# Graph network: attention with float32 scores in row halves, a lower bound made on ScalarE, and ones multiplied with sums of two weight tiles

**Profiler page.** How to read it: one execution, slowest core, us unless ns; L and a number is a source line. 1 busy time by engine, 2 the same in 40 slices (tenths; PEclk the granted TensorE clock), 3 DMA queues, 4 the chain that set the end, 5 groups by cost and what they waited for, 6 DMA issues and landing times. The chain is left out here.

```text
span 6427.5 us, 176716 instructions
## 1 busy us (share of the span) xinstructions
PE 5591.4 (87%) x42237; PEld 3845.4 (60%) x42238; DVE 4221.4 (66%) x13361; ACT 2377.1 (37%) x4971; POOL 3078.4 (48%) x3217
## 2 busy tenths in 40 slices
PE   0599999999999939999999999995786999995978
PEld 0466666666666636666666666664763333334968
DVE  5577777777777757777777777776227666665131
ACT  0244444444444414444444444442013444441000
POOL 0477777777777727777777777772000000000000
PEclk9899999999999959999999999997877999996979
DMA  1344444444444424444444444441841322223947
GB/s 48 83 106 106 108 108 109 109 108 107 108 108 109 110 49 106 108 109 110 108 109 109 109 108 108 109 107 35 323 167 53 97 86 86 91 79 125 365 195 306
DMA packets 706052, 768.37 MB, mean 120 GB/s; under 512 B 375941, under 2 KB 628909, under 8 KB 680885
## 3 DMA queue, kind: packets, MB, share of 16 engines
q1 hardware_dynamic: 584087, 583.69, 30.2%
q0 software_dynamic: 102400, 105.06, 8.9%
q10 hardware_dynamic: 19488, 78.68, 3.2%
HBM read 678.14 MB, written 88.81 MB: 119 GB/s over the span
## 5 line engine op out<-in xcount | busy, mean ns | idle before, releaser
L686 POOL DMA_INDIRECT gat_rows<-rows_scr,gat_idx x3200 | 3065.9, 958 | 1244.5 <-issue 1031.9
L733 DVE TENSOR_SCALAR adj_hot_key<-adj_iota_key,adj_winbase,adj_key 128x392 bf16<-128x392 int16 x2416 | 948.9, 393 | 0.0
L936 PE MATMUL gat_sps<-gat_relu,gat_att 128*128 128x256 f32 x3200 | 906.7, 406 | 0.0
L832 ACT ACTIVATE gat_weightsT<-gat_tps 128x512 f32<-128x512 f32 x800 | 477.7, 597 | 1153.8 <-PE gat_tps L946 1143.9
L818 ACT ACTIVATE gat_weights<-gat_masked,gat_newtop 128x512 f32<-128x512 f32 x800 | 577.4, 722 | 868.6 <-DVE gat_newtop L786 688.3
L894 PE MATMUL gat_counts<-adj_hot_key,adj_hot_lo 128*128 128x392 bf16 x2416 | 726.0, 334 | 154.2 <-DVE adj_hot_key L733 57.4
L732 DVE TENSOR_SCALAR adj_hot_lo<-adj_iota_lo,adj_low 128x128 bf16<-128x128 int16 x2416 | 665.9, 276 | 213.4 <-issue 186.0
L953 PE MATMUL gat_aps<-gat_rows,gat_weightsT 128*128 128x65 f32 x6400 | 803.3, 268 | 0.0
L953 PEld LDWEIGHTS gat_aps<-gat_rows,gat_weightsT 128*128 128x128 f32 x6400 | 777.6, 192 | 0.0
L936 PEld LDWEIGHTS gat_sps<-gat_relu,gat_att 128*128 128x128 f32 x3200 | 543.1, 189 | 179.4 <-issue 137.5
L921 PE MATMUL gat_mps<-gat_ea,gat_we 128*128 128x256 f32 x1600 | 525.0, 410 | 138.4 <-DMA gat_xr<-xr_scr 95.7
(11 more groups left out here) (312 smaller groups left out, 6919.3 us busy)
## 6 DMA issues: line engine op xcount, KB each, us to landing
gcn_sum_adj<-adj_scr SPq DMA_DIRECT2D x98, 1568.0 KB, 8.5
gat_dstb<-dst_scr SPq DMA_DIRECT2D x800, 128.0 KB
gat_ea<-in_ea SPq DMA_DIRECT2D x800, 128.0 KB
gin_sum_adj<-adj_scr SPq DMA_DIRECT2D x49, 1568.0 KB, 8.5
adj_scr<-adj_tiles ACTq DMA_DIRECT2D x48, 1568.0 KB
at_adj<-adj_scr SPq DMA_DIRECT2D x84, 896.0 KB
gat_rows<-rows_scr,gat_idx POOLq DMA_INDIRECT x3200
gat_xr<-xr_scr SPq DMA_DIRECT2D x1600, 24.0 KB
```

What stands on the lines that cost most here:

```text
L686: pool.indirect_dma_start(rows[:, u, c, 0:ROW], None, rows_d, bass.IndirectOffsetOnAxis(ap=idx[:, u, c:c + 1], axis=0)).then_inc(s_g[u], 16)
L733: dve.tensor_scalar(plan.hot_key[:, slot, :], plan.iota_key[:], plan.winbase[:, bass.ds(w, 1)], plan.key[:, bass.ds(c, 1)], ALU.add, ALU.i ...
L936: last = pe.matmul(sps[j][:, h * (GE // 2):(h + 1) * (GE // 2)], att[:, h, :], relu[:, j, :], start=True, stop=True)
```

**Timings so far.**

| what | before |
|---|---|
| time, median of 3 (lowest to highest) | 6457.6 us (6454.27 to 6459.28) |
| time of the profiled execution | 6429.31 us |
| its span | 6427.5 us |
| PE busy, whole span | 5591.4 us (87%) |
| DVE busy, whole span | 4221.4 us (66%) |
| ACT busy, whole span | 2377.1 us (37%) |
| first and last start of a score matmul (L1396) | 4914.8 and 5791.2 us |

**Computes.**

```python
def _L2_gnn_ref(x, edge_index, qk_w, qk_b, v_w, v_b, o_w, o_b, ln_g, ln_b):
    qk = x @ qk_w.T + qk_b            # queries and keys are the same, [6250, 64]
    v = x @ v_w.T + v_b
    src, dst = edge_index             # 200000 edges
    scores = jnp.sum(qk[dst] * qk[src], axis=-1) / math.sqrt(v.shape[-1])
    scores = jnp.clip(scores, -5.0, 5.0)
    seg_max = jax.ops.segment_max(scores, dst, num_segments=n)
    e = jnp.exp(scores - seg_max[dst])
    attn = e / jax.ops.segment_sum(e, dst, num_segments=n)[dst]
    out = jax.ops.segment_sum(attn[:, None] * v[src], dst, num_segments=n)
    ...
```

**Change tried.**

- The queries/keys are made already turned, in a phase of its own (`keys_and_values`), in float32 and twice: in partitions 0 to 63 and again in 64 to 127. Splitting and turning in the attention phase are gone.
- A score tile is one float32 matmul of 64 rows; even key tiles use rows 0 to 63 of PE, odd ones rows 64 to 127. The 512 query columns are copied into a buffer of their own by a DMA per group.
- For three key tiles of four ACT runs two operations, Relu(s/8 + 5) and then Exp(r - 5), which is the lower bound; DVE then does the upper bound and the multiplication in one `scalar_tensor_tensor`. The fourth tile stays as before: one Exp on ACT, clip and multiply on DVE.
- DVE adds the weights of two neighbouring key tiles (`at_two`, 8 buffers), and PE multiplies ones with these sums, four of them after every second quad, in place of eight single tiles.

```diff
@@ -1292,7 +1292,84 @@
 
 
 @phase
-def attention(nc, k, adj_d, qkv, out, ident, identb, ones):
+def keys_and_values(nc, k, h, w_d, keys, values, ident):
+
+    s_w, s_one, s_turned, s_ht, s_keys, s_vals, s_kout, s_vout = (
+        k.sem("kv_" + x) for x in ("w", "one", "turned", "ht", "keys", "values", "keys_out", "values_out"))
+    groups = tile_groups()
+    last = len(groups) - 1
+    with ExitStack() as own:
+        wk = k.sb("kv_wk", [D + 1, 2, D], F32, own)
+        wv = k.sb("kv_wv", [D + 1, D], F32, own)
+        ht = k.sb("kv_ht", [D + 1, 2, TG * P], F32, own)
+        turned = [k.ps(f"kv_tp{j}", [P, TG * P], F32, own) for j in range(2)]
+        kp = [k.ps(f"kv_kp{j}", [P, TG * P], F32, own) for j in range(2)]
+        vp = [k.ps(f"kv_vp{j}", [P, 512], F32, own) for j in range(2)]
+        block = own.enter_context(nc.Block())
+
...
+            def apply(g):
+                a, z = groups[g]
+                n = (z - a) * P
+                pe.wait_ge(s_ht, g + 1)
+                if g >= 2:
+                    pe.wait_ge(s_kout, g - 1)
+                    pe.wait_ge(s_vout, g - 1)
+                    pe.nop(nofuse=True)
+                pe.matmul(kp[g % 2][:, 0:n], wk[:].rearrange("p a f -> p (a f)"), ht[:, g % 2, 0:n],
+                          start=True, stop=True).then_inc(s_keys, 1)
+                for t in range(a, z):
+                    op = pe.matmul(vp[g % 2][:, (t - a) * D:(t - a + 1) * D], ht[:, g % 2, (t - a) * P:(t - a + 1) * P],
+                                   wv[:], start=True, stop=True)
+                op.then_inc(s_vals, 1)
+
...
+@phase
+def attention(nc, k, adj_d, keys, values, out, ident, ones):
 
     GT = 4
     GROUPS = NT // GT
@@ -1305,51 +1382,25 @@
     NQD = len(quads)
     END = NT - 1
     AHEAD = 64
+    PAIRS = NT // 2
+    LOWS = END // Q * (Q - 1)
     LOW, HIGH = float(np.exp(-5.0)), float(np.exp(5.0))
 
-    s_set, s_tr, s_copied = k.sem("at_set"), [k.sem(f"at_turned{j}") for j in range(2)], [k.sem(f"at_copied{j}") for j in range(2)]
+    s_set, s_ask = k.sem("at_set"), [k.sem(f"at_ask{j}") for j in range(2)]
     s_in = [k.sem(f"at_in{j}") for j in range(SLOTS_IN)]
+    s_low, s_late, s_sum = k.sem("at_low"), k.sem("at_late"), k.sem("at_sum")
     s_score, s_exp, s_clip, s_weight, s_quad, s_evac, s_fold, s_out = (
         k.sem("at_" + n) for n in ("score", "exp", "clipped", "weight", "quad", "evac", "folded", "out"))
     with ExitStack() as own:
-        sides = k.sb("at_sides", [P, NT, 5, P], BF16, own)
         fold = k.sb("at_fold", [P, D], F32, own)
         pick = k.sb("at_pick", [P, 1], F32, own)
-        with ExitStack() as prep:
-            split = k.sb("at_split", [P, NT, 3, D], BF16, prep)
-            turned = [k.ps(f"at_turned{j}", [P, 5, P], BF16, prep) for j in range(4)]
-            block = prep.enter_context(nc.Block())
-
-            @block.vector
-            def _(dve):
-                split3(dve, qkv[:, :, 0:D], lambda j: split[:, :, j, :], out[:])
-                dve.tensor_tensor(fold[:], ident[:, 0:D], ident[:, D:P], ALU.add)
-                dve.tensor_reduce(pick[:], ident[:].rearrange("p (a b) -> p a b", b=32)[:, :, 0], AX.X, ALU.add)
-                dve.drain().then_inc(s_set, 1)
-                for t in range(0, NT, 2):
-                    dve.wait_ge(s_tr[0], t // 2 + 1)
-                    dve.tensor_copy(sides[:, t, :, :], turned[t % 4][:]).then_inc(s_copied[0], 1)
-
-            @block.scalar
-            def _(act):
-                for t in range(1, NT, 2):
-                    act.wait_ge(s_tr[1], t // 2 + 1)
-                    act.activation(sides[:, t, :, :], turned[t % 4][:], ACT.Copy).then_inc(s_copied[1], 1)
-
-            @block.tensor
-            def _(pe):
-                pe.wait_ge(s_set, 1)
-                for t in range(NT):
-                    if t >= 4:
-                        pe.wait_ge(s_copied[t % 2], t // 2 - 1)
-                    for c, pair in enumerate(((0, 1), (2, 0), (0, 0), (1, 1), (0, 2))):
-                        for half, part in enumerate(pair):
-                            last = pe.transpose(turned[t % 4][half * D:half * D + D, c, :], split[:, t, part, :], identb[:])
-                    last.then_inc(s_tr[t % 2], 1)
-
+        five = k.sb("at_five", [P, 1], F32, own)
+        minus = k.sb("at_minus", [P, 1], F32, own)
+        ask = k.sb("at_ask", [P, 2, GT, P], F32, own)
         adj = k.sb("at_adj", [P, SLOTS_IN, GT, PIECE * P], BF16, own)
         ex = k.sb("at_ex", [P, 5, GT * P], F32, own)
         wt = k.sb("at_wt", [P, 9, GT * P], F32, own)
+        two = k.sb("at_two", [P, 8, GT * P], F32, own)
         sums = k.sb("at_sums", [P, GT * P], F32, own)
         dens = k.sb("at_dens", [P, GT * P], F32, own)
         den = k.sb("at_den", [P, 2, GT], F32, own)
@@ -1366,6 +1417,18 @@
 
             return g * NT + (c + 1 + AHEAD)
 
+        def lows_of(g, c):
+
+            return g * LOWS + ((c // Q * (Q - 1) + c % Q if c >= 0 else c + 1) + 1 + FREE)
+
+        def directs_of(g, q):
+
+            return g * NQD + (q + 1 + FREE)
+
+        def sums_of(g, pair):
+
+            return g * PAIRS + (pair + 1 + FREE)
+
         def quads_of(g, j):
 
             return g * NQD + (j + 1 + FREE)
@@ -1379,23 +1442,41 @@
                     sp.dma_start(adj[:, p % SLOTS_IN, 0:tiles, :],
                                  adj_d[bass.ds(g * GT, tiles), :, p * PIECE * P:(p + 1) * PIECE * P].rearrange("a p f -> p a f")
                                  ).then_inc(s_in[p % SLOTS_IN], 16)
-            with sp.Fori(0, GROUPS) as g:
-                group(g, GT)
+            def ask_next(g, slot):
+                sp.wait_ge(s_score, (g - 1) * NT)
+                sp.nop(nofuse=True)
+                sp.dma_start(ask[:, slot, :, :], keys[:, bass.ds(g * GT, GT), :]).then_inc(s_ask[slot], 16)
+
+            for slot in range(2):
+                sp.dma_start(ask[:, slot, :, :], keys[:, slot * GT:slot * GT + GT, :]).then_inc(s_ask[slot], 16)
+            group(0, GT)
+            with sp.Fori(0, GROUPS // 2 - 1) as i:
+                ask_next(i * 2 + 2, 0)
+                group(i * 2 + 1, GT)
+                ask_next(i * 2 + 3, 1)
+                group(i * 2 + 2, GT)
+            sp.wait_ge(s_score, (GROUPS - 1) * NT)
+            sp.dma_start(ask[:, 0, 0:LAST, :], keys[:, GROUPS * GT:NT, :]).then_inc(s_ask[0], 16)
+            group(GROUPS - 1, GT)
             group(GROUPS, LAST)
 
         @block.tensor
         def _(pe):
             pe.sem_inc(s_quad, FREE)
-
-            def scores(g, j, tiles):
+            pe.wait_ge(s_set, 1)
+
+            def scores(g, j, tiles, odd):
                 for c in range(*quads[j]):
-                    before = g * NT + (c - 3 if c >= 4 else c - 4 if c else 0)
-                    pe.wait_ge(s_exp, before + FREE)
-                    to = sps[c % 4][:, 0:tiles * P]
-                    ask = lambda part: sides[:, bass.ds(g * GT, tiles), 2 + part, :]
-                    pe.matmul(to, sides[:, c, 1, :], ask(2), start=True, stop=False)
-                    pe.matmul(to, sides[:, c, 0, :], ask(1), start=False, stop=False)
-                    pe.matmul(to, sides[:, c, 0, :], ask(0), start=False, stop=True).then_inc(s_score, 1)
+                    if c % Q == Q - 1:
+                        pe.wait_ge(s_exp, directs_of(g, c // Q - 1 if c >= Q else -2))
+                    elif c == 0:
+                        pe.wait_ge(s_exp, directs_of(g, -1))
+                    else:
+                        pe.wait_ge(s_low, lows_of(g, c - Q))
+                    rows = slice(c % 2 * D, c % 2 * D + D)
+                    pe.matmul(sps[c % 4][:, 0:tiles * P], keys[rows, c, :],
+                              ask[rows, odd, 0:tiles, :].rearrange("p a n -> p (a n)"),
+                              start=True, stop=True).then_inc(s_score, 1)
 
             def total(g, j, tiles):
                 a, z = quads[j]
@@ -1403,14 +1484,25 @@
                 if j == 0:
                     pe.wait_ge(s_evac, g + 1)
                 pe.wait_ge(s_weight, weights_of(g, z - 1))
+                if j == NQD - 1:
+                    for h in range(2):
+                        at = slice(h * w // 2, (h + 1) * w // 2)
+                        pe.matmul(vps[h * D:h * D + D, at], values[:, END, :], wt[:, wt_slot(END), at], start=False, stop=True)
+                    for h in range(4):
+                        at = slice(h * w // 4, (h + 1) * w // 4)
+                        last = pe.matmul(dps[32 * h:32 * h + 32, at], ones[:, 0:32], wt[:, wt_slot(END), at],
+                                         start=False, stop=True)
+                    last.then_inc(s_quad, 1)
+                    return
                 for c in range(a, z):
                     h = c % 2
-                    pe.matmul(vps[h * D:h * D + D, 0:w], qkv[:, c, D:2 * D], wt[:, wt_slot(c), 0:w],
-                              start=(c < 2), stop=(c + 2 >= NT))
-                for c in range(a, z):
```

(170 more changed lines are left out.)

**Estimate beforehand.** The prediction took TensorE to bound the attention loop. From 6457.6 us it took off 125 us in the loop and 45 us ahead of it, giving 6288 us, with a range from 6225 to 6375 us.

**Effect.** The kernel now needs 2.3% less time.

The changed kernel takes 6308.62 us (median of 4, 6305.76 to 6313.32) against 6455.94 us (median of 4, 6451.61 to 6459.28): ratio 0.9773, 95% interval 0.9758 to 0.9789. It is 147 us faster. One thing is needed to read the profiles: the profiled execution of the kernel before, 6429.31 us, was 27 us quicker than that kernel's median; the last experiment shows in which stretches it was quicker.

A forecast was written before the change was run, and what follows sets the result against it.

The follow-up runs named there:

- the last experiment: The kernel before, with no edit, profiled a second time: 6460.77 us.

**Why the prediction was right in its bound and its loop, and wrong ahead of the loop.**

**Main cause of the outcome.** The kernel went from 6455.94 to 6308.62 us. The attention loop was bound by TensorE, and its score matmuls became shorter: three bfloat16 matmuls per key tile, 2.69 us a quad of four tiles, became one float32 matmul of 64 rows, and two of these run side by side in the two row halves: 1.92 us of work a quad, 1.92 to 2.45 us in mid-group with the waits in it. With this change and the new phase ahead of the loop alone, everything else as before, the kernel took 6324.12 us: 131 of the 147 us. With all of the change kept, but every score matmul put in the same row half, four score matmuls took 3.63 us and the kernel 6523.71 us, slower than before it was changed.

**That TensorE bound the loop** (busy 200 of 200 us at full clock): right. The loop with the score change alone followed TensorE's work to 0.04 us a quad (4.78 against 4.74).

**That the score matmuls of two row halves overlap like the column halves of the values:** right; 1.87 us were expected for a quad's scores and 1.92 at best measured.

**That TensorE, ScalarE and VectorE would then hold each other up at about 4.7 us a quad, where TensorE needs 4.25, a gain of 125 us in the loop:** right in kind, and a little small. Two quads take 8.75 to 9.22 us in mid-group, 4.38 to 4.61 us for one; a group of 49 key tiles went from 71.25 to 59.48 us, and the loop gained 134.5 us. Adding up TensorE's own work in a group (scores at 1.92 us a quad, values at 1.87, denominators at 0.5, the single last tile and the turning of the sums) gives 55.3 us; the other 4.2 us it waits for ScalarE. In every quad whose scores take more than 1.92 us, the fourth score matmul starts 0.05 us after the end of the ScalarE operation that empties the fourth score bank. At the start of each group 3.65 us pass from scores to values in place of 1.92, the last 0.54 of them idle until ScalarE has copied out the old sums. Few buffers are a part of it: with 9 and 17 buffers for exponentials and weights in place of 5 and 9, all pairs in mid-group took 8.75 us and the kernel 6298.88 us, 10 us less. The rest was read from the traces; no run took it away.

**That ScalarE and VectorE come to the brink of the bound:** right. They are 87% and 85% busy. With the sums of two weight tiles but all clips left on VectorE, VectorE was busy for 595.92 of 600 us and the kernel took 6328.55 us; with the lower bound on ScalarE but no sums it took 6346.10 us; with neither, 6324.12 us. Only as a pair do they gain, 15 us. The prediction charged ScalarE 0.6 us for each operation; Relu with a bias took 0.69 us and the second Exp 0.73 us, but by their starts the seven operations of a quad take 4.03 us, within the 4.2 us of the prediction. That is more than the 3.79 us that TensorE has to do in a quad without denominators, and there TensorE waits.

**That most of the 65 us of splitting and turning would go, some 15 us be given back, and 45 us be gained ahead of the loop:** this step failed. Measured from the first matmul of the linear map (or of the new phase) to the first score, the gain was 1.2 us against one profiled execution of the kernel before, and 11.9 us against a second one, which lies at that kernel's usual time. Three things were wrong in it. The 65 us were a window of the profile (4850 to 4915 us) that also held the linear map; splitting and turning were only the 36 us from its end to the first score (4878.5 to 4914.8 us in the first execution). And the new phase is dearer than the linear map that it replaces by more than 15 us: it took 52.8 us (4870.6 to 4923.4 us), all of it at a granted clock of 0.50, that is 1.2 GHz. The linear map took 21.9 us in the first execution, where its clock rose to 2.4 GHz from 4867 us on, and 32.3 us in the second, where it stayed at 1.2 GHz. So the phase costs 31 us more, or 20.5 us at equal clock. Then another 4.1 us went to waiting for the copy of the first queries. In the second execution that makes 36.5 - 20.5 - 4.1 = 11.9 us. The forecast of 6288 us was 21 us below the measured time, because this term was 33 us too large and the loop's 10 us too small; that it came so near is in part luck, since the two errors have opposite signs.

**What to carry to other kernels.**

Where TensorE bounds a loop and the contraction is 64 rows, put neighbouring products in the two row halves with banks of their own: side by side, a score tile cost 0.48 us as one float32 matmul, against 0.67 us as three bfloat16 ones on 128 rows, and in one row half alone 0.91 us. Before work is moved off the bounding engine, add it to the one that takes it: the sums here were worth nothing until another change had made room on VectorE. Look, too, at what the bounding engine waits for on an engine that is 87% busy: here a score bank that is emptied late, and a copy at the start of each group. And price a phase from its own first and last instruction, not from a window that also holds its neighbour, and look at the clock it runs at, since a short phase that starts on a slow clock may never leave it, as the new phase here did not.

**What the runs showed of the hardware that was not expected.**

- The granted clock stayed at 0.50 (1.2 GHz) through 53 us in which TensorE was busy for 51.02 us, in the new phase, whose matmuls are all float32. The same happened over 33 us of the float32 linear map in one profile of the kernel before, while in another profile of the same program it rose after some 10 us. In the loop behind it, float32 matmuls of 512 columns ran at a granted clock of 1.00 (200 of 200 us), so float32 alone does not keep it down. The Trainium skill, "TensorE: Matmul & The Clock Gate", Part 1, tells of a full clock once the engine is kept busy; by busy time alone this trace does not agree, and the measurement decides. What in these matmuls keeps the clock down was not tested.
- That difference of clock alone made 10.4 us between two executions of one program in a phase of 22 or 32 us. Their loops agreed to 0.2 us (881.4 and 881.6 us).
- `scalar_tensor_tensor` on 128x512 float32 with bfloat16 counts takes 687 ns, no more than the plain multiplication (685 ns): the upper bound came for nothing on VectorE.
- A busy share says little once two matmuls share the array: PE shows 594.7 of 600 us both at 59.48 and at 58.39 us a group, because the row of a quad's scores stretches (2.52 us against 1.99) while its fourth matmul waits for a bank.
